# Weight products of a decoder layer paired by row half and moved behind later maxima, with dummy matmuls between

### Which function is being tuned?

```python
def _L0_xattn_ref(x, y, Wq, Wkv, Wproj, bproj):      # H = 16 heads, DK = 64
    q = (x @ Wq).reshape(b, lq, H, DK).transpose(0, 2, 1, 3)
    kv = (y @ Wkv).reshape(b, lkv, 2, H, DK).transpose(2, 0, 3, 1, 4)
    k, v = (kv[0], kv[1])
    atten = softmax(jnp.einsum('bhid,bhjd->bhij', q, k) * SCALE, axis=-1)
    res = jnp.einsum('bhij,bhjd->bhid', atten, v)
    res = res.transpose(0, 2, 1, 3).reshape(b, lq, H * DK)
    out = res @ Wproj + bproj
```

### What was edited?

The products of M, and those of U, are issued in pairs, even head then odd head, so that successive products read rows 0 to 63 and 64 to 127 in turn and write two banks. U's first two groups are made together ahead of the loop of maxima (eight products instead of four); the other two follow inside the loop as four pairs, behind maxima 9, 11, 13 and 15, where twelve single products stood behind maxima 7 to 18. Behind every other maximum except 6 now stands a dummy matmul (two behind the first four), in bank 7. ScalarE copies U out after the four q tiles instead of one group before them. The first q1 tile takes another bank.

```diff
-        ORDER = [[(n, 0) for n in ("xT", "qkv", "S0", "PT0", "c0", "c2")] + [("c0", 1)],
+        ORDER = [[(n, 0) for n in ("xT", "qkv", "S0", "PT0", "c0", "c2", "q1")] + [("c0", 1)],
...
-        FREE = [("S1", 0), ("PT1", 0), ("c1", 0), ("q1", 0), ("q2", 0), ("q3", 0)]
-        FREE_BANK = [5, 4, 5, 4, 0, 1]
+        FREE = [("S1", 0), ("PT1", 0), ("c1", 0), ("q2", 0), ("q3", 0)]
+        FREE_BANK = [5, 4, 5, 0, 1]
...
-        T_BANK, M_BANK, U_BANK = [0, 1, 2, 3, 4, 4], [0, 1, 2, 3], [5, 5, 5, 5]
+        T_BANK, M_BANK, U_BANK = [0, 1, 2, 3, 4, 4], [0, 1, 2, 3], [5, 4]
...
-            def make_m(g):
-
-                if g == 0:
+            def make_m(h):
+
+                if h == 0:
                     pe.wait_ge(wT_ready, 4)
                 for k in range(4):
-                    a, q = 4 * (g // 2) + k, g % 2
-                    ins = pe.matmul(bank[M_BANK[g]][:, k * P:k * P + E], wqT[q * DK:(q + 1) * DK, a, :],
-                                    wkT[q * DK:(q + 1) * DK, a, :], start=True, stop=True)
-                ins.then_inc(mu_full, 1)
+                    for q in range(2):
+                        ins = pe.matmul(bank[M_BANK[2 * h + q]][:, k * P:k * P + E], wqT[q * DK:(q + 1) * DK, 4 * h + k, :],
+                                        wkT[q * DK:(q + 1) * DK, 4 * h + k, :], start=True, stop=True)
+                        if k == 3:
+                            ins.then_inc(mu_full, 1)
 
-            def make_u(g, k):
-
-                if g == 0 and k == 0:
+            def make_u(h, k):
+                if h == 0 and k == 0:
                     pe.wait_ge(wT_ready, 5)
                     pe.wait_ge(cT_ready, 2)
                     pe.wait_ge(ld_wproj, 16)
-                if g == 2 and k == 0:
+                if h == 1 and k == 0:
                     pe.wait_ge(wT_ready, 6)
-                if g >= 1 and k == 0:
-                    pe.wait_ge(mu_ready, 4 + g)
-                a, q = 4 * (g // 2) + k, g % 2
-                ins = pe.matmul(bank[U_BANK[g]][0:E, k * P:(k + 1) * P], wvT[q * DK:(q + 1) * DK, a, :],
-                                wproj[q * DK:(q + 1) * DK, a, :], start=True, stop=True)
-                if k == 3:
-                    ins.then_inc(mu_full, 1)
+                    pe.wait_ge(mu_ready, 5)
+                for q in range(2):
+                    ins = pe.matmul(bank[U_BANK[q]][0:E, k * P:(k + 1) * P], wvT[q * DK:(q + 1) * DK, 4 * h + k, :],
+                                    wproj[q * DK:(q + 1) * DK, 4 * h + k, :], start=True, stop=True)
+                    if k == 3:
+                        ins.then_inc(mu_full, 1)
...
             for j in range(NMAX):
                 if j == 6:
-                    pe.wait_ge(qlo_ready, QG)
+                    pe.wait_ge(mu_ready, 6)
                     turn_weight(5)
-                if 7 <= j < 19:
-                    make_u(1 + (j - 7) // 4, (j - 7) % 4)
                 maximum(0, j)
                 if j == 0:
-                    pe.wait_ge(mu_ready, 5)
-                if j < 7:
-                    first_warm(5, 2 if j < 4 else 1)
-                if j >= 19:
-                    first_warm(1, WARM[10])
-            first_warm(1, WARM[11])
+                    pe.wait_ge(qlo_ready, 1)
+                if j in (9, 11, 13, 15):
+                    make_u(1, (j - 9) // 2)
+                elif j != 6:
+                    first_warm(7, 2 if j < 4 else 1)
+            first_warm(7, WARM[11])
...
-            make_u(0)
             for g in range(QG):
                 prep(f"q{g}", 0)
+            make_u(0)
+            make_u(1)
             turn_weight(5)
-            for g in range(1, 4):
-                make_u(g)
+            make_u(2)
+            make_u(3)
```

More of the change, by code:

```diff
@@ L796, in _ @@
             prep("S1", 0)
-            for g in range(4):
-                make_m(g)
+            for h in range(2):
+                make_m(h)
             pe.wait_ge(ld_small, LD_SMALL)
@@ L1068, in make_u @@
                 act.wait_ge(mu_full, g + 5)
-                copy(U[:, heads(g), :], bank[U_BANK[g]][0:E, :].rearrange("p (a k) -> p a k", k=P)).then_inc(mu_ready, 1)
+                copy(U[:, heads(g), :], bank[U_BANK[g % 2]][0:E, :].rearrange("p (a k) -> p a k", k=P)).then_inc(mu_ready, 1)
             def split_context(b):
```

### What did one profiled run look like?

One profiled execution on the slowest core, in us unless ns is written; L12 is line 12 of the kernel. 1 busy time (PEld: TensorE's weight loads), 2 busy tenths in 40 slices (PEclk: granted clock), 3 DMA queues, 4 the chain that ended last, 5 costly groups with the idle time before them and its releaser, 6 DMA issues.

```text
span 753.7 us, 19381 instructions
## 1 busy us (share of the span) xinstructions
PE 720.9 (96%) x7844; PEld 538.4 (71%) x7844; DVE 589.2 (78%) x1232; ACT 547.6 (73%) x1116; POOL 41.7 (6%) x78
## 2 busy tenths in 40 slices
PE   8899999999999999999999999999999999997897
PEld 5546777778777777787778777877777777655696
DVE  5657979797979797979797979797979786239943
ACT  3429788978897889797979797979797879314321
POOL 1000000000000000000000000000020000022200
PEclk9959999999999999999999999999999999999989
DMA  6200250000000000000000000000000000100000
GB/s 163 75 9 24 65 192 33 2 33 1 33 1 32 3 32 2 30 5 32 2 24 10 33 1 20 14 30 4 2 2 2 1 2 2 32 1 0 2 1 25
DMA packets 9163, 18.39 MB, mean 24 GB/s; under 512 B 1003, under 2 KB 4595, under 8 KB 9076
## 3 DMA queue, kind: packets, MB, share of 16 engines
q1 hardware_dynamic: 8148, 17.00, 7.3%
q10 hardware_dynamic: 928, 0.15, 0.2%
HBM read 16.24 MB, written 0.46 MB: 22 GB/s over the span
## 4 chain that ended last, share of the span: by engine, by line
PE 56%; DVE 19%; ACT 17%; issue 5%; DMA 2%; SPq 0%; POOL 0%; DVEq 0%; ACTq 0%
DVE mx L1322 7%; PE bank L685 7%; PE bank L686 6%; PE bank L687 6%; PE bank L663 5%; DVE plo L1336 5%; PE bank L704 5%; PE bank L706 5%; PE bank L705 4%; ACT phi L1135 4%; ACT prob L1133 4%; PE bank L885 3%; ACT cT L1047 2%; PE bank L612 2%; DMA cf<-in_ctx 2%
## 5 line engine op out<-in xcount | busy, mean ns | idle before, releaser
L1336 DVE TENSOR_TENSOR plo<-prob,phi 125x512 f16<-125x512 f32 (+1 forms) x384 | 235.7, 617 | 61.5 <-ACT phi L1135 59.0
L1133 ACT ACTIVATE prob<-bank 125x512 f32<-125x512 f32 (+1 forms) x384 | 210.4, 548 | 75.0 <-PE bank L687 71.5
L1322 DVE TENSOR_REDUCE mx<-bank 128x1 f32<-128x500 f32 x336 | 216.4, 670 | 6.4 <-PE bank L663 6.1
L1135 ACT ACTIVATE phi<-bank 125x512 f16<-125x512 f32 (+1 forms) x384 | 210.2, 547 | 0.0
L704 PE MATMUL bank<-cs,phi 125*128 125x97 f16 x1344 | 205.4, 207 | 0.5 <-DVE plo L1336 0.5
L706 PE MATMUL bank<-cs,plo 125*128 125x97 f16 x1344 | 204.6, 206 | 0.0
L705 PE MATMUL bank<-cs,phi 125*128 125x96 f16 x1344 | 204.1, 206 | 0.0
L705 PEld LDWEIGHTS bank<-cs,phi 125*128 125x128 f16 x1344 | 130.7, 97 | 31.5
L704 PEld LDWEIGHTS bank<-cs,phi 125*128 125x128 f16 x1344 | 130.0, 97 | 27.7 <-DVE plo L1336 9.5
L685 PE MATMUL bank<-qhi,cT 97*125 97x512 f16 (+1 forms) x384 | 141.0, 367 | 1.2 <-ACT phi L1135 0.8
L686 PE MATMUL bank<-qlo,cT 96*125 96x512 f16 (+1 forms) x384 | 136.5, 355 | 0.0
(11 more groups left out here) (236 smaller groups left out, 888.9 us busy)
## 6 DMA issues: line engine op xcount, KB each, us to landing
cf<-in_ctx SPq DMA_DIRECT2D x16, 562.5 KB
fc<-in_L_ffn_fc2s SPq DMA_DIRECT2D x1, 2048.0 KB, 18.9
wkv<-in_L_xattn_Wkv SPq DMA_DIRECT2D x2, 384.0 KB, 10.5
wq<-in_L_xattn_Wq SPq DMA_DIRECT2D x1, 512.0 KB, 5.3
wproj<-in_L_xattn_Wproj SPq DMA_DIRECT2D x1, 512.0 KB, 15.3
x1p<-x SPq DMA_DIRECT2D x2, 224.0 KB
out<-res SPq DMA_DIRECT2D x2, 224.0 KB, 2.7
xin<-in_x SPq DMA_DIRECT2D x1, 224.0 KB
```

The lines of the kernel that those rows point to most:

```text
L1133: act.activation(prob[i % 3][:, 0:HW[g]], src, ACT.Exp).then_inc(prob_ready, 1)
L1135: act.activation(phi[i % 3][:, 0:HW[g]], src, ACT.Exp).then_inc(phi_ready, 1)
L1322: dve.tensor_reduce(mx[:, j // GROUPS, j % GROUPS:j % GROUPS + 1], mx_bank(b, j)[:, 0:GW], X, ALU.max).then_inc(mx_done, 1)
L1336: dve.tensor_tensor(plo[i % 3][:, 0:HW[g]], prob[i % 3][:, 0:HW[g]], phi[i % 3][:, 0:HW[g]], ALU.subtract).then_inc(plo_ready, 1)
```

### How fast was the old version?

| | before |
|---|---|
| time, median of 3 runs | 753.86 us (751.55 to 755.59) |
| profiled execution, its own time | 755.44 us |
| its span | 753.7 us |
| TensorE busy | 720.9 us (96%) |
| VectorE busy | 589.2 us (78%) |
| ScalarE busy | 547.6 us (73%) |
| mean granted TensorE clock | 0.982 of full speed |

### Faster or slower?

The edit hardly moved the run time (-0.38%).

The changed kernel takes 752.66 us (median of 20 runs, 746.58 to 753.53) against 753.92 us before (20 runs, 751.55 to 759.62): a ratio of 0.9962, 95% interval 0.9947 to 0.9978. It is faster by about 0.4%, some 3 us (the medians lie 1.3 us apart, the means of the runs 2.8), and not by the 6 that were forecast. The 20 runs fall into two heaps: five lie between 746.58 and 748.55 us, with a mean granted clock of 0.995 to 0.998 over the whole execution, and fifteen between 751.29 and 753.53, with 0.985 to 0.991.

A forecast was written before the change was run, and what follows sets the result against it. The start-up's loop of 21 maxima was taken as serial with the 16 batches, VectorE setting its pace if the clock holds. Terms: 5.0 - 0.5 + 2.0 - 0.3 = 6.2 us saved, giving 747.6 us, between 743.5 and 752.5.

The forecast's parts named there:

- the pairing of M: In the start-up: issuing M's products in pairs was taken as hidden behind the context's transfer, with no term in the sum.
- The loop of maxima: Start-up, last fourteen maxima: if the clock holds, VectorE sets the pace, 9.3 us instead of 14.3, saving 5.0 us.
- The charge of 0.5 us for the pairs: In the loop's four turns with a pair of U products, up to two products of 0.39 us each: 0.5 us lost in all.
- Why the clock holds in the loop: Eleven of the last fourteen turns carry a dummy or nothing instead of a U product, and dummies keep TensorE's array full.
- The first scores, 2 us: After the loop: 5.29 us of TensorE work at 0.53 clock halves, but ScalarE's 3.73 us bounds it; 2 us saved.
- Four more U products ahead of the q tiles: In the start-up, before the q tiles: mostly behind the wait for the norm, costing about 0.3 us.
- The forecast's way to the other side: Clock falls later, inside the batches, some 17 us at half: costs about 8.5 us, ends at 756; slower had chance 0.09.

### Why was the prediction right in the loop and wrong in the sum?

The forecast was 747.6 us; 752.66 was measured. The gain was to come from the start-up, where VectorE reduces 21 blocks of maxima and TensorE had run at half its granted clock. Its mechanism there was right. What failed is a side remark that the sum put at nothing: that the pairing of M, the folded product Wq Wk^T, is hidden.

- *The loop of maxima, 5.0 us less 0.5 for the pairs of U's products (U is the folded Wv Wproj).* Right in kind and 1 us short in size: 5.5 us were gained where 4.5 were forecast. VectorE reduces eighteen maxima in a row with no gap (11.44 us, 0.64 each where the forecast took 0.67), at full clock, where it had idled some 0.5 us before most of the last fourteen. The charge of 0.5 us for the pairs was not needed: a pair takes 0.46 us, as long as one product did at the same clock. The Trainium skill's page "TensorEngine Tiling (Array Packing)", section "When to Use Tiling", names a contraction of 64 or less as the case for two row tiles; the trace agrees, by that 0.46 us. Of the last fourteen turns ten carry a dummy or nothing, and not eleven as the forecast counted; no term of its sum used that number.
- *Why the clock holds in the loop.* The forecast gave it to fewer products and to the dummies together (matmuls that write a bank nobody reads). With the dummies left out behind eight of the maxima (and the start-up kept at full clock) the clock fell to 0.50 in the loop again and the kernel took 749.7 instead of 746.5 us. So the dummies are needed; whether they would do it alone, among as many single products as before, was not run.
- *The first scores, 2 us.* 1.5 us measured, up to the second pair's first transpose. ScalarE's exponentials bound them, as supposed.
- *Four more U products ahead of the q tiles (the first use of M), 0.3 us.* Nothing: the eight take 1.12 us as four pairs, where four single ones took 1.11, and the transpose behind them still waits 0.58 us for VectorE's norm.
- *The pairing of M "is hidden behind the context's transfer".* This is the step that failed. M is indeed off the path: what follows starts at 19.57 us in both kernels, released by ScalarE. But M in pairs takes 0.68 us less (2.03 us instead of 2.71), and TensorE spends that time idle. In the profiled execution it waits 2.77 us instead of 1.23 (the other 0.86 us of the difference came from an earlier start of M, which varies between executions). The granted clock falls from 1.00 to 0.50 in the wait and stays there until some 29 us, and TensorE's work on the path is slowed: the first q tile starts 4.4 us later. That takes back more than half of the 7 us that the loop and the scores gain. Without it the sum would have come out near, 7.0 us measured for 6.2 forecast; that is luck in part, since the loop gave 1.0 more, the scores 0.5 less and the U products cost nothing.

That this is the main cause is shown by four variants. With seven more dummy matmuls ahead of the wait the kernel took 746.52 us, 0.9905 of the time before (the change itself 0.9962); the q tile started at 29.42 us instead of 33.70, and the last sum of the last batch was copied 4.4 us sooner. With three more, 0.65 us of work, it took 747.12 us, ratio 0.9922. With M alone put back in its old order it took 748.39 us, ratio 0.9929. And the kernel before with M alone in pairs took 755.75 us, ratio 1.003, slower by little more than the noise; in its trace the q tile started at 34.00 us instead of 29.28. The fall does not come in every execution, and the change moved how often. Above 751 us lay fifteen of twenty runs of the changed kernel, four of eleven with M in the old order, one of six with three more dummies, none of four with seven more. That these are the executions that lost the clock in this wait is inferred: the mean granted clock on record is 0.991 or less in each of them, and 0.993 or more in all the others of these four kernels, but only one execution of each kernel was traced.

The forecast's way to the other side was a clock that falls later, inside the batches. It fell earlier instead. The range, 743.5 to 752.5 us, holds the five faster runs and misses the median by 0.2 us, since most runs belong to the slower heap.

What stays open is what decides one execution. A wait of 2.71 us kept full clock in one (M in the old order), a wait of 2.77 us lost it in another. The Trainium skill's page "TensorE: Matmul & The Clock Gate", section "What's actually happening", says that the clock is either 1.2 or 2.4 GHz, by how busy the array has been, and that the monitor runs freely, not tied to a kernel's start. The rows agree on the two levels (0.50 and 1.00). The two heaps would fit a monitor that runs freely, but no run here observes it.

### What carries over to other kernels?

An engine that waits has no free time to give where its clock follows its work: before speeding up something that is off the path, look at the wait that it lengthens, and fill it with dummy work if the clock could fall there. Here 0.65 us of dummies ahead of one wait moved the ratio from 0.9962 to 0.9922, some 3 us, and the median by 5.5 us. And where single runs of a kernel fall into heaps, a change can move the share of each heap rather than the heaps: one profile shows only one of them, and the median can jump from one to the other.

### What did the runs show of the hardware?

- Two fp32 products of 64 rows each, one in rows 0 to 63 and one in rows 64 to 127, writing two banks, took 0.46 us together, as long as one alone at the same clock of 1.00. For M, whose sixteen products were paired too, the whole fell from 2.71 to 2.03 us only.
- After the wait the granted clock stayed at 0.50 for some 10 us, while the profile has TensorE busy for 4.43 of 5 and 5.98 of 6 us; its longest row there is the 32 instructions of 18 columns, 3.17 us.
- At 0.50 a row was not quite twice as long: four dummies took 1.91 us instead of 1.03, one product of U 0.67 instead of 0.39.
- A wait of 2.71 us left the clock at 1.00 in one execution, waits of 2.77 and 2.94 us ended at 0.50 in two others.
